# Counting edges and finishing the output on VectorE instead of GpSimd and ScalarE, in a graph layer on one core

## The diff under test

The four counting operations of GpSimd (`count_chunks`) are made by VectorE, for the first stage just before `most_in_chunks(0)`, for the others between the maxima of tile 10 and `maxima_more`, and `most_in_chunks(k + 1)` is moved there too, from behind the maxima of tile 11. ScalarE's `positive` and GpSimd's `add_x` become one VectorE operation, `positive_and_x`, at tile 3 of the next stage. TensorE's `turn_h` now waits for it.

```diff
@@ gpsimd
-            count_chunks(0)
             for k in range(G):
...
-                if k > 0:
-                    add_x(k - 1)
-                if k + 1 < G:
-                    count_chunks(k + 1)
...
-            add_x(G - 1)
@@ scalar
-                if k > 0:
-                    positive(k - 1)
...
-            positive(G - 1)
@@ tensor
             def turn_h(g):
                 pe.wait_ge(h_done, NT * (g + 1))
-                wait(pe, relu_done, g)
+                wait(pe, y_done, g)
@@ vector
+            def count_chunks(g):
+                dve.wait_ge(rows_in, 32 * (g + 1))
+                wait(dve, over_summed, 2 * (g - 1) + 1)
+                v.tensor_scalar(above[:], last_row[:], MARK, 1.0 - MARK, ALU.is_ge, ALU.mult).then_inc(counting, 1)
+                dve.wait_ge(counting, COUNT_OPS * g + 1)
+                v.tensor_tensor(in_chunk[:], last_row[:], above[:], ALU.add).then_inc(counting, 1)
+                dve.wait_ge(counting, COUNT_OPS * g + 2)
+                v.tensor_scalar(clipped[:], in_chunk[:], float(STATIC), None, ALU.min).then_inc(counting, 1)
+                dve.wait_ge(counting, COUNT_OPS * g + 3)
+                v.tensor_tensor(in_both[:], clipped[:, 0, :], clipped[:, 1, :], ALU.add).then_inc(counting, 1)
...
+            def positive_and_x(g):
+                dve.wait_ge(fin_done, g + 1)
+                wait(dve, out_st[g % 2], 16 * (g // 2))
+                v.scalar_tensor_tensor(y[:, g % 2, :, :], misc[:].rearrange("p (t c) -> p t c", t=NT), 0.0, xs[:, g % XB, :, :],
+                                       ALU.max, ALU.add).then_inc(y_done, 1)
...
                         if k == 0:
+                            count_chunks(0)
                             most_in_chunks(0)
...
+                    if i == 3 and k > 0:
+                        positive_and_x(k - 1)
...
                     if i == TILES - 2:
+                        if k + 1 < G:
+                            count_chunks(k + 1)
+                            most_in_chunks(k + 1)
                         maxima_more(k)
-                if k + 1 < G:
-                    most_in_chunks(k + 1)
                 join(k)
+            positive_and_x(G - 1)
```

More of the change, by code:

```diff
@@ L188, in gnn_layer @@
         fin_done = sem("fin_done")
-        relu_done = sem("relu_done")
         y_done = sem("y_done")
@@ L371, in split_b @@
                 g_.tensor_copy(b_row[0:1, 2, :], b_t[:]).then_inc(b_split, 1)
[L373 to L390, removed]
             def make_keys(g):
@@ L516, in over_room @@
                 nc.scalar.activation(over_pair[:], pair_of[:], ACT.Copy, scale=over_sum[:, 0:1]).then_inc(over_done, 1)
[L518 to L522, removed]
             def select(g):
```

## What the kernel has to compute

```python
h = jnp.maximum(_layernorm(x), 0.0)               # x: (8, 1024, 128) f32
mask = adj != 0                                   # adj: (8, 1024, 1024) int32
vals, idx = jax.lax.top_k(jnp.where(mask, pri, neg_inf), 25)
feats = jnp.where(valid[..., None], h[idx], neg_inf)
agg = feats.max(axis=2)
degree = mask.sum(axis=-1)
agg = jnp.where((degree <= 25)[..., None], jnp.maximum(agg, 0.0), agg)
out = x + jax.nn.relu(jnp.concatenate([h, agg], -1) @ W + b)
```

## Where the time went without the edit

| | |
|---|---|
| median time (lowest to highest of 3) | 520.01 us (519.58 to 520.1) |
| the profiled execution's own time | 518.01 us |
| its span | 516.1 us |
| granted TensorE clock, mean of the span | 0.964 |
| PE / DVE / ACT / POOL busy | 455.9 / 388.0 / 288.2 / 151.5 us |
| TensorE idle before prefix L726, until DVE acc L916 was done | 15.7 us, 10 times |
| further items (L916), and one of them | 31, 689 ns |
| 128x1024 comparison on DVE (L847), shortest seen in a stage from 250 to 280 us | 0.48 us |

### One profiled run, no edit

One profiled execution on the slowest core, in us unless ns is written; L12 is line 12 of the kernel. 1 busy time (PEld: TensorE's weight loads), 2 busy tenths in 40 slices (PEclk: granted clock), 3 DMA queues, 4 the chain that ended last, 5 costly groups with the idle time before them and its releaser, 6 DMA issues.

```text
span 516.1 us, 8523 instructions
## 1 busy us (share of the span) xinstructions
PE 455.9 (88%) x2155; PEld 214.0 (41%) x2206; DVE 388.0 (75%) x661; ACT 288.2 (56%) x526; POOL 151.5 (29%) x269
## 2 busy tenths in 40 slices
PE   0549999999979799996998989989999999999983
PEld 0114453544335244442443534444444545454532
DVE  1528887898848658986696868868889898888742
ACT  5747765665676657467367664767474655242210
POOL 2242333333203313333230333212433333332200
PEclk9979999999989989998999999999999999999986
DMA  8999645565253262812635336263725040000000
GB/s 247 323 295 275 152 168 99 188 88 195 47 127 121 41 204 54 223 57 46 196 82 116 132 62 207 60 130 122 198 85 82 23 83 21 2 22 2 21 1 20
DMA packets 94403, 59.60 MB, mean 115 GB/s; under 512 B 69521, under 2 KB 86162, under 8 KB 94354
## 3 DMA queue, kind: packets, MB, share of 16 engines
q1 hardware_dynamic: 94354, 59.00, 43.8%
HBM read 37.88 MB, written 4.19 MB: 82 GB/s over the span
## 4 chain that ended last, share of the span: by engine, by line
PE 68%; issue 12%; DVE 10%; DMA 4%; ACT 2%; POOL 1%; ACTq 1%; DVEq 1%; SPq 1%; POOLq 0%
PE got L686 50%; PE prefix L631 6%; DVE acc L902 6%; PE misc L754 3%; DVE pick_low L832 3%; PE prefix L726 3%; PE misc L755 3%; DVE acc L916 2%; DMA adj_i<-in_adj_dram 2%; DMA last_row<-rank 1%; PE misc L739 1%; PE misc L750 1%; PE small L640 1%; DMA maskT<-adj_a 1%; ACT off_by L537 1%
## 5 line engine op out<-in xcount | busy, mean ns | idle before, releaser
L902 DVE TENSOR_TENSOR acc<-acc,got 128x1024 f32<-128x1024 f32 x160 | 194.9, 1218 | 66.5 <-PE got L686 64.6
L686 PE MATMUL got<-pick_low,hpart 128*128 128x512 bf16 x746 | 187.0, 385 | 4.5 <-DVE pick_low L832 1.5
L686 PE MATMUL got<-pick_high,hpart 128*128 128x512 bf16 x757 | 174.6, 387 | 1.4 <-issue 0.5
L686 PEld LDWEIGHTS got<-pick_high,hpart 128*128 128x128 bf16 x768 | 76.1, 100 | 97.2 <-issue 11.2
L686 PEld LDWEIGHTS got<-pick_low,hpart 128*128 128x128 bf16 x768 | 73.2, 99 | 93.4 <-issue 10.8
L457 ACT CAST rank<-prefix 128x1024 bf16<-128x1024 f32 x60 | 60.5, 1008 | 36.8 <-PE prefix L631 21.6
L444 ACT ACTIVATE adj_a<-adj_i 128x1024 bf16<-128x1024 uint32 x64 | 67.1, 1048 | 1.1 <-DMA adj_i<-in_adj_dram 0.6
L490 ACT COPY acc<-got 128x1024 f32<-128x1024 f32 x30 | 30.4, 1012 | 57.8 <-PE got L686 57.2
L380 POOL TENSOR_SCALAR above<-last_row 16x256 bf16<-16x256 bf16 x16 | 17.5, 1096 | 135.1 <-DMA last_row<-rank 135.1
L832 DVE TENSOR_SCALAR pick_low<-rank 128x2048 bf16<-128x2048 bf16 x64 | 56.1, 899 | 0.0
L358 POOL TENSOR_TENSOR hpart<-hrest,hpart 128x512 bf16<-128x512 f32 x16 | 18.6, 1160 | 119.9 <-ACT hpart L482 119.9
(11 more groups left out here) (86 smaller groups left out, 392.0 us busy)
## 6 DMA issues: line engine op xcount, KB each, us to landing
adj_i<-in_adj_dram SPq DMA_DIRECT2D x15, 2048.0 KB, 8.5
out_dram<-y SPq DMA_DIRECT2D x16, 256.0 KB, 2.4
xs<-in_x_dram SPq DMA_DIRECT2D x14, 256.0 KB, 3.0
adj_i<-in_adj_dram SPq DMA_DIRECT2D x4, 512.0 KB, 6.7
maskT<-adj_a SPq DMA_TRANSPOSE x64, 3.3
xs<-in_x_dram SPq DMA_DIRECT2D x1, 512.0 KB, 9.7
last_row<-rank SPq DMA_DIRECT2D x32, 4.0 KB, 1.7
w_t<-in_L_gnn_W_dram SPq DMA_DIRECT2D x1, 128.0 KB
```

What stands on the lines that cost most here:

```text
L686: made = nc.tensor.matmul(bank, hpart[:, (k // 2) % 2, chunk, part, :], pick[:, level, chunk, :], start=(first and part == 0), stop=(last ...
L902: v.tensor_tensor(acc[:, k % 2, i % 2, :, :], acc[:, k % 2, i % 2, :, :], got[i % 2][:], ALU.max).then_inc(max_done, 1)
```

## A guess before measuring

The prediction took TensorE, busy for 88% of the span, to set the pace. Its terms, -3.1 - 1.2 + 5 - 1.5, gave about -1 us and so 519.2 us, between 514.5 and 525.

## On the chip

The kernel now needs 1.5% more time.

| | before | after |
|---|---|---|
| median time (lowest to highest of 4) | 519.8 us (519.14 to 520.1) | 527.25 us (527.22 to 528.42) |
| ratio, 95% interval | | 1.0151 [1.0133, 1.0168] |
| span of the profiled execution | 516.1 us | 525.5 us |
| TensorE idle before a further item's matmuls, until VectorE's maxima of an earlier one | 15.7 us, 10 times | 23.5 us, 10 times |

The change makes the kernel slower by 1.5%. The two profiled executions lie 9.4 us apart, the medians 7.45 us: the profiled execution of the kernel before (518.01 us) was one of its shorter ones. In the changed kernel the maxima are line 881, those of further items line 895, their matmuls line 691, the matmuls into `got` line 651, `pick_low` line 797.

A forecast was written before the change was run, and what follows sets the result against it.

The forecast's parts named there:

- The start and the end: First count off GpSimd's chain at the start: about 3.1 us less; one VectorE output operation at the end: about 1.2 us less.
- The output's operation at tile 3: In the 15 stages between, VectorE's added output operation, about 0.7 us, should vanish in gaps.
- the maxima of tile 11 come about 1 us later: At stage boundaries the count delays these maxima about 1 us, after the reduction goes away and some branching hides under it.
- The term of 5 us: Total loss forecast at the stage boundaries from the count standing between the maxima of tile 10 and the further items.
- The stages with three or more further items: Four or five such stages, where TensorE already waits for VectorE, were to show all of the 1 us delay.
- The stages with none or one: With no further item the delay was to be covered; with one or two some 0.2 us was to show.
- TensorE's own tile 11 covers that: In stages with no further item, TensorE's work on tile 11 was to hide the about 1 us delay.
- The relief of VectorE from GpSimd: VectorE's picks run slowly beside GpSimd; moving the count takes off perhaps 1.5 us where VectorE is behind.
- The forecast's other side: Strongest opposing case: VectorE has no slack at the boundary, every stage loses the full 1 us, and the time becomes 526 us.

## Review

### Why the prediction missed

The prediction said 519.2 us, between 514.5 and 525, from four terms: 3.1 us off at the start, 1.2 us off at the end, 5 us lost at the stages' boundaries, 1.5 us won back as VectorE's comparisons run without GpSimd beside them. Measured were 527.25 us against 519.8 before, ratio 1.0151. (Stages are numbered from 0; further items are what is left over for chunks with more edges than the 12 tiles of a stage hold.)

**The main cause of the outcome** is the place of the count: its four operations and the reduction stand on VectorE between the maxima of tile 10 and those of the further items, for whose buffers TensorE waits. There they delay the first further item by 1.44 us, and the maxima of tile 11 with it. With the same work placed behind the further items the kernel took 516.71 us, 0.9951 of the time before; with the output's part of the change undone and the count left in that place it took 529.04 us, 1.0199; and with the five operations added to the old kernel in that place, their results unused, 536.03 us, 1.0332.

- **The start and the end: right in themselves.** The four operations of the first count ended 3.0 us sooner (31.71 us against 34.69; 3.1 was forecast). Of this 1.2 us was given back at the first boundary, where the next count stands, so that the first stage closed 1.8 us sooner. At the end 1.23 us was saved (1.2 forecast). With the output's part alone the ratio was 0.9966 [0.9938, 0.9993]; as these executions differ by more than 5 us among themselves, the 1.23 us read in the trace are the better evidence.
- **The output's operation at tile 3 (0.69 us a stage) vanishes in gaps: right, within 0.7 us in all.** With it alone, seven stages of 26 to 27 us took 185.13 us together, and 185.15 before; the six richest in items took 200.20 us, and 199.52 before.
- **The failed step: "the maxima of tile 11 come about 1 us later", and the 5 us made of it.** The term of 5 us measured 13.55 us: 10.65 us in the six stages with three to five further items and 2.90 us in the seven with none or one, the relief from GpSimd (below) already taken off. The delay ahead of the first further item was 1.44 us (it starts 3.23 us after the maxima of tile 10, 1.79 before). The prediction took off the reduction and let some of the branching hide under it. The reduction did run beside the branching, but before the change the reading of the loop's length was hidden already, and now it came out into the open. VectorE's sequencer needs 0.30 + 0.19 us for it, before and after the change; here the instructions of that line in the changed kernel (duration ns min/median/max, first and last start us):

```profile
L886 DVEq TENSOR_LOAD <-more x16: 298/302/392, 56.6 to 507.7; - x16
L886 DVEq FUSED_REGOPS  x16: 183/190/196, 56.9 to 508.0; - x16
```

  Before, this ran under the 1.22 us of the maxima of tile 10: in stage 7 the load began at 272.1 us, with the maxima (272.13). Now it stands behind the waits of the four counting operations. There it began at 278.1 us, as the last of them started (278.03), 0.8 us after the maxima had ended, and the reading with a check behind it took until 278.7 us: together the 1.4 us. The reduction, 0.40 us, ran beside it. With the count alone moved, where the clock stayed up in this stage, the maxima of tile 11 came 8.21 us after those of tile 10, and 6.79 us before: 1.42 us later, not 1.
- **The stages with three or more further items: the mechanism right, the size off by more than two.** Four or five such stages at 1 us each were forecast; there are six that count, and together they got 10.65 us longer (199.52 to 210.17 us), with the clock in it (below).
- **The stages with none or one: covered or 0.2 us, it said.** They got 0.41 us each, 2.90 us in seven. The timeline of one without any item (stage 5 of the changed kernel) shows the wait that "TensorE's own tile 11 covers that" denied: the maxima of tile 11 start 3.10 us after those of tile 10 (1.64 us before), and TensorE waits 0.53 us for them before the second tile of the next stage.

```profile
213.94 1.22 DVE L881 TENSOR_TENSOR acc<-acc,got 128x1024 f32<-128x1024 f32 x1 [0.17 <-PE got L651]
...
217.04 1.22 DVE L881 TENSOR_TENSOR acc<-acc,got 128x1024 f32<-128x1024 f32 x1 [0.61 <-PE got L651]
...
218.32 1.47 PE L651 MATMUL got<-pick_low,hpart 128*128 128x512 bf16 x6 [0.53 <-DVE acc L881]
```

- **The relief of VectorE from GpSimd: right in kind, and in these stages worth more than its 1.5 us.** In the timeline of stage 5 of the kernel before, two comparisons took 2.42 us beside GpSimd (1.29 us for two in the changed kernel, where it is quiet), and the maxima of tile 10 started late. They now start 0.8 to 0.9 us sooner, counted from the final maximum of the stage before, in five of the seven. With the five operations added and GpSimd's count kept, the seven stages took 8.01 us longer and not 2.90, so the relief paid for about 5 us. (That run also kept the old reduction, but behind the maxima of tile 11, and it is for these that TensorE waited: 1.44 us in stage 5, and 0.53 us in the changed kernel.) In stages rich in items no relief shows: the maxima of tile 10 came no sooner, 20.9 us after the final maximum of the stage before in the old kernel and 21.1 us in the changed one.

```profile
209.09 2.42 DVE L832 TENSOR_SCALAR pick_low<-rank 128x2048 bf16<-128x2048 bf16 x2
...
211.44 1.21 DVE L902 TENSOR_TENSOR acc<-acc,got 128x1024 f32<-128x1024 f32 x1
...
213.08 1.22 DVE L902 TENSOR_TENSOR acc<-acc,got 128x1024 f32<-128x1024 f32 x1 [0.44 <-PE got L686]
```

  The Trainium skill, page "SBUF — State Buffer", section "SBUF: two separate sides", says that VectorE in a two-port mode and GpSimd take a shared pair of ports as an exclusive lock, so that one fully waits for the other. The traces agree in direction: the same comparison took 0.68 us alone and 1.15 us beside GpSimd's count.
- **Not in the prediction at all: TensorE's clock.** With longer waits in stages 3 to 9, TensorE was granted 1.2 GHz there for longer: 17.1 us before and with the output's part alone, 23.9 us after the change and with the five operations added, 27.3 us with the count alone moved, 10.2 us with the count behind the further items. In stage 7 of the changed kernel tile 11 took 4.31 us at half clock; with the count alone moved it took 2.75 us at full clock after a wait about as long (3.16 against 2.99 us), and the stage was 1.56 us shorter. Of the 4.31 us, 3.2 us ran at half clock, and half of that was lost; so the 6.8 us more of such stretches cost at most about 3.4 of the 10.65 us. This part is an estimate: no run changed the clock and nothing else, and nearly the same wait was followed by either level. Elsewhere the kernel before was at 1.2 GHz for longer, 3.4 us more in the first stage and 3.2 us more in stage 15, which took 1.09 us less after the change. Over the whole span the mean granted clock was 0.964 before and 0.966 after, so a lower clock does not account for the 1.5% as a whole.

  The Trainium skill, page "TensorE: Matmul & The Clock Gate", section "HAM oscillation — how this bites in real kernels", says that a kernel which leaves TensorE idle between bursts loses the clock again and again. In the changed kernel four of the five stretches in stages 3 to 9 do come in the stages with the four longest waits for further items (2.79 to 3.52 us), the fifth in one with 2.02 us; a wait of 2.08 us in stage 8 was followed by none.

The forecast's other side, "every stage loses the full 1 us", came with a time, 526 us, that was nearer to the measured one than its likeliest case. That is luck: fifteen stages at 1 us and its other terms add up to about 529 us (520 + 15 - 3.1 - 1.2 - 1.5), and the mechanism was another, as most of the loss sits in six stages.

### What to carry to other kernels

An operation that moves to an engine with idle time costs by the place where it is put more than by its length: here 1.4 us ahead of the release of a buffer that TensorE waits for made the kernel 1.5% slower, and the same change with the count one step later, where VectorE waits for TensorE, took 0.5% less than the kernel before. Before placing it, look at what the next instructions hide now (a register read for a loop's length ran under the operation in front of it) and at which of them another engine waits for. Where TensorE is the one that waits, look at its granted clock too, stage by stage and over the whole span.

### What the runs showed of the hardware

- After two nearly equal waits (2.99 and 3.16 us) TensorE's clock was once halved for 3.4 us and once not, in the same stage of two kernels; the difference was 1.56 us in that stage.
- Of a VectorE loop whose length lies in memory, the read takes 0.49 us (302 ns for the load, 190 ns for the register's part) and overlapped an operation already running (it began at 272.1 us, as an operation of 1.22 us started), but not the waits that stood in front of it (it began at 278.1 us, when the last of them had been met).
- GpSimd took 1.08, 0.67, 1.68 and 0.43 us for the four small operations at the start that VectorE made in 0.21 to 0.29 us each, at the start and in the middle of the kernel.
